# Edge first layer as products of all 128 rows, and the gate bias added by VectorE

## What was changed

The 64 features of a group already stood twice in the 128 rows of `rbf`, loaded by two DMAs. The first layer then used 64 rows at a time: two products of 64 rows (one for each half of the hidden units) for each of three parts, six per group. Now the host stores each group's features twice, one DMA brings all 128 rows, and one tile `rbs` holds the high parts in rows 0 to 63 and the low parts in rows 64 to 127. A product of all 128 rows with the high weights gives high by high plus high by low, and one with the low weights gives the rest, the low by low part among it: four products per group. The low part is now made for 64 rows alone, in place.

The second layer's bias was given to PSUM by two products of 64 rows before the gates. It is now added by VectorE: one tensor_tensor over both banks of a group (128 x 1024) from PSUM into the tile `th`, on which ScalarE's tanh then works in place. What frees the banks for TensorE is this addition, no longer the tanh.

```diff
-        rbs = [[part(fr, (4096, 10752)[k] + EG * i, EG) for k in range(2)] for i in range(2)]
-        b2r = part(fr, 11776, 2 * D)
-        pick = part(fr, 12288, P)
+        rbs = [part(fr, 4096 + EG * i, EG) for i in range(2)]
...
-                    for half in range(2):
-                        sp.dma_start(rbf[p][half * RB:(half + 1) * RB, :],
-                                     rbf_d[ds(i, 1), :, :].rearrange("a r e -> (a r) e")).then_inc(s_rbf[p], 16)
+                    sp.dma_start(rbf[p][:, :], rbf_d[ds(i, 1), :, :].rearrange("a r e -> (a r) e")).then_inc(s_rbf[p], 16)
...
-                    act.copy(rbs[p][0], rbf[p][:, :]).then_inc(s_rhi, 1)
+                    act.copy(rbs[p], rbf[p][:, :]).then_inc(s_rhi, 1)
...
                 def tanh(i, p):
-                    act.wait_ge(s_w2, (n0 + i) * 2 + 6)
-                    act.wait_ge(s_msg, n0 + i + HB - 1)
-                    act.activation(th[p].rearrange("p s d -> p (s d)"), ps[:, 2 + 4 * p:4 + 4 * p, :].rearrange("p b n -> p (b n)"),
-                                   ACT.Tanh, scale=0.5).then_inc(s_th, 1)
+                    act.wait_ge(s_zb, (n0 + i) * 2 + 6)
+                    act.activation(th[p], th[p], ACT.Tanh, scale=0.5).then_inc(s_th, 1)
...
-                    dve.tensor_tensor(rbs[p][1], rbf[p][:, :], rbs[p][0].bitcast(f32), ALU.subtract).then_inc(s_rlo, 1)
+                    q = slice(RB, P)
+                    dve.tensor_tensor(rbs[p][q, :], rbf[p][q, :], rbs[p][q, :].bitcast(f32), ALU.subtract)\
+                        .then_inc(s_rlo, 1)
...
+                def bias(i, p):
+                    dve.wait_ge(s_w2, (n0 + i) * 2 + 6)
+                    dve.tensor_tensor(th[p].rearrange("p (b s) d -> p b (s d)", b=2), ps[:, 2 + 4 * p:4 + 4 * p, :],
+                                      b2bc[:, :, :].rearrange("p s d -> p (s d)").unsqueeze(1)
+                                      .to_broadcast([P, 2, 2 * D]), ALU.add).then_inc(s_zb, 2)
...
                 def message(i, h, p):
-                    dve.wait_ge(s_th, n0 + i + 3)
+                    dve.wait_ge(s_th, n0 + i + 1)
...
                 def step(i, h, p, before=3, after=3):
 
+                    bias(i, p)
                     if after > 2:
                         rbf_low(i + 3, 1 - p)
...
                 def up(i, p):
                     pe.wait_ge(s_rlo, n0 + i + 3)
                     pe.wait_ge(s_silu, (n0 + i) * 2 + 4)
-                    for a, b in PARTS:
-                        for m in range(DC):
-                            q = slice(m * RB, (m + 1) * RB)
-                            last = mm(ps[:, m, :], W1s[b][q, m * P:(m + 1) * P], rbs[p][a][q, :],
-                                      start=(a, b) == PARTS[0], stop=(a, b) == PARTS[-1])
-                            if (a, b) == PARTS[-1]:
-                                last.then_inc(s_w1, 1)
+                    for m in range(DC):
+                        for k in range(2):
+                            last = mm(ps[:, m, :], W1s[k][:, m * P:(m + 1) * P], rbs[p], start=k == 0, stop=k == 1)
+                        last.then_inc(s_w1, 1)
 
                 def gates(i, p):
-                    pe.wait_ge(s_th, n0 + i + 1)
-                    for b in range(2):
-                        q = slice(b * RB, (b + 1) * RB)
-                        mm(ps[:, 2 + 4 * p + b, :], pick[q, :], b2r[q, :], start=True, stop=False)
                     pe.wait_ge(s_hlo, n0 + i + 2)
                     for s in range(ET):
+                        if s % 2 == 0:
+                            pe.wait_ge(s_zb, (n0 + i) * 2 + s // 2 + 1)
                         for c in range(DC):
                             for a, b in PARTS:
                                 last = mm(ps[:, 2 + 4 * p + s // 2, (s % 2) * D:(s % 2 + 1) * D],
                                           h1s[p][a][:, c, s * P:(s + 1) * P], W2s[b][:, c, :],
-                                          start=False, stop=s % 2 == 1 and c == DC - 1 and (a, b) == PARTS[-1])
+                                          start=c == 0 and (a, b) == PARTS[0], stop=c == DC - 1 and (a, b) == PARTS[-1])
```

More of the change, by code:

```diff
@@ L147, in gps_layer @@
         v_b = sb("v_b", [P, NT * 8])
-        v_c = sb("v_c", [P, 32])
+        v_c = sb("v_c", [P, NT * 8])
         ssq = sb("ssq", [P, NT * 8])
@@ L174, in gps_layer @@
         msg = [part(big, EV + ET * D * (4 + i), ET, D) for i in range(2)]
-        fr = sb("fr", [P, 12 * 1024 + 128], f32r)
+        fr = sb("fr", [P, 12 * 1024], f32r)
         h1s = [[part(fr, EG * DC * (2 * i + k), DC, EG) for k in range(2)] for i in range(2)]
-        rbs = [[part(fr, (4096, 10752)[k] + EG * i, EG) for k in range(2)] for i in range(2)]
-        b2r = part(fr, 11776, 2 * D)
-        pick = part(fr, 12288, P)
+        rbs = [part(fr, 4096 + EG * i, EG) for i in range(2)]
         W1s = [part(fr, 5120 + D * k, D) for k in range(2)]
@@ L304, in gps_layer @@
         s_w2 = sem("edge_w2_done")
+        s_zb = sem("edge_bias_added")
         s_th = sem("edge_tanh_done")
@@ L716, in _ @@
             act.wait_ge(s_par, 16 * NPAR)
-            for dst, src in ((W1s[0], W1[:, :]), (W2s[0], W2[:, :, :]), (b2r, b2bc[:, :, :].rearrange("p s d -> p (s d)"))):
+            for dst, src in ((W1s[0], W1[:, :]), (W2s[0], W2[:, :, :])):
                 act.copy(dst, src).then_inc(s_whi, 1)
@@ L724, in rbf_high @@
                 def rbf_high(i, j, p):
-                    act.wait_ge(s_rbf[p], (h0 + j + 1) * 32)
+                    act.wait_ge(s_rbf[p], (h0 + j + 1) * 16)
                     act.wait_ge(s_w1, (n0 + i) * 2 + 2)
-                    act.copy(rbs[p][0], rbf[p][:, :]).then_inc(s_rhi, 1)
+                    act.copy(rbs[p], rbf[p][:, :]).then_inc(s_rhi, 1)
                 def silu(i, p):
@@ L974, in _ @@
             dve.sem_inc(s_hlo, 1)
-            dve.sem_inc(s_th, 2)
+            dve.sem_inc(s_zb, 4)
             dve.sem_inc(s_msg, HB)
@@ L1028, in _ @@
                 if t == NT + 3:
[L1029 to L1034, removed]
+                    dve.wait_ge(s_whi, 2)
                     dve.tensor_tensor(W1s[1], W1[:, :], W1s[0].bitcast(f32), ALU.subtract)
@@ L1636 @@
         "first": np.asarray(dst)[::EG].reshape(1, NG),
-        "rbf": rbf.reshape(NG, EG, RB).transpose(0, 2, 1),
+        "rbf": np.tile(rbf.reshape(NG, EG, RB).transpose(0, 2, 1), (1, P // RB, 1)),
         "W1": L0_gnn_W1, "b1": np.asarray(L0_gnn_b1).reshape(DC, P).T, "W2": L0_gnn_W2, "b2": L0_gnn_b2,
```

## What the kernel has to compute

```python
xn = _layernorm(x)
# _L0_gnn_ref(h=xn, edge_index, rbf=edge_attr_64, ...)
gate = sigmoid(silu(rbf @ W1 + b1) @ W2 + b2)      # rbf 50000x64, W1 64x256, W2 256x256
msg = gate * h[src]
aggr = segment_sum(msg, dst)
upd = silu(concatenate([h, aggr]) @ U1 + c1) @ U2 + c2
```

## The kernel as it stood

| what | value |
|---|---|
| time, median of 3 (lowest to highest) | 1228.95 us (1226.52 to 1229.54) |
| the profiled execution's own time | 1227.31 us |
| its span | 1225.5 us |
| mean granted TensorE clock over the span | 0.961 |
| busy share PE, DVE, ACT, POOL | 91%, 62%, 54%, 70% |
| chain of waits that ended last: PE, DVE, POOL | 85%, 4%, 3% |
| lines of that chain: L1413 gates, L1424 scatter, L1399 up, L1408 bias | 24%, 15%, 7%, 3% |
| feature loads (L409) | 196 DMAs of 128 KB, 3.0 us to landing |

### Profiler output for the unedited kernel

How to read it: one execution, slowest core, us unless ns; L and a number is a source line. 1 busy time by engine, 2 the same in 40 slices (tenths; PEclk the granted TensorE clock), 3 DMA queues, 4 the chain that set the end, 5 groups by cost and what they waited for, 6 DMA issues and landing times.

```text
span 1225.5 us, 24322 instructions
## 1 busy us (share of the span) xinstructions
PE 1117.6 (91%) x8316; PEld 990.4 (81%) x8316; DVE 758.8 (62%) x1197; ACT 661.1 (54%) x1011; POOL 852.4 (70%) x781
## 2 busy tenths in 40 slices
PE   4895999999999999999999997996469999999992
PEld 2464888888888888888888887995359999999992
DVE  7765665555665555665555652675857777777770
ACT  3452656655556655556655553442027676676761
POOL 5877888888888888888878875640246676777752
PEclk9997999999999999999999998996789999999996
DMA  7211444444444444444444420222328888888864
GB/s 231 66 44 57 128 127 125 130 126 123 122 127 126 129 126 122 123 127 125 129 130 122 123 81 3 86 69 70 103 68 242 228 238 229 226 238 226 229 148 122
DMA packets 117243, 165.20 MB, mean 135 GB/s; under 512 B 16945, under 2 KB 89702, under 8 KB 117094
## 3 DMA queue, kind: packets, MB, share of 16 engines
q1 hardware_dynamic: 85494, 95.12, 25.7%
q0 software_dynamic: 31104, 68.19, 21.5%
q10 hardware_dynamic: 560, 0.79, 0.2%
HBM read 145.55 MB, written 21.68 MB: 136 GB/s over the span
## 4 chain that ended last, share of the span: by engine, by line
PE 85%; DVE 4%; POOL 3%; issue 3%; DMA 1%; SPq 1%; ACT 0%; DVEq 0%; POOLq 0%; PEld 0%; ACTq 0%; PEldq 0%
PE ps L1413 24%; PE ps L1424 15%; PE ps L1581 15%; PE ps L1593 7%; PE ps L1399 7%; PE ps L1408 3%; PE ps L1468 3%; PE ps L1340 2%; PE ps L1485 2%; PE ps L1476 1%; PE ps L1568 1%; PE ps L1349 1%; PE ps L1499 1%; PE ps L1350 1%; PE ps L1333 1%
## 5 line engine op out<-in xcount | busy, mean ns | idle before, releaser
L1413 PEld LDWEIGHTS ps<-fr 128*128 128x128 f32 x2352 | 287.1, 191 | 24.7 <-issue 24.7
L1413 PE MATMUL ps<-fr 128*128 128x256 f32 x2352 | 307.0, 287 | 0.0
L588 POOL DMA_INDIRECT big<-xn_rows,srcs x200 | 254.2, 1271 | 60.8 <-issue 60.8
L588 POOL DMA_INDIRECT hgx<-xn_rows,srcs x192 | 244.2, 1272 | 58.5 <-issue 58.5
L1082 DVE TENSOR_TENSOR fr<-h1f,fr 128x1024 fp32r<-128x1024 f32 x98 | 120.0, 1225 | 253.5 <-ACT fr L736 253.4
L733 ACT ACTIVATE h1f<-ps,b 128x512 f32<-128x512 f32 x196 | 123.9, 683 | 243.9 <-PE ps L1399 243.3
L1424 PEld LDWEIGHTS ps<-oh,big 128*128 128x128 f32 x1568 | 182.3, 191 | 35.6 <-issue 34.1
L1424 PE MATMUL ps<-oh,big 128*128 128x96 f32 x1568 | 198.0, 280 | 1.4 <-DVE big L1103 1.4
L1581 PE MATMUL ps<-fr 128*128 128x256 f32 x1536 | 191.5, 284 | 2.7 <-issue 1.4
L1581 PEld LDWEIGHTS ps<-fr 128*128 128x128 f32 x1536 | 188.1, 193 | 3.4 <-issue 1.8
L664 POOL DMA_INDIRECT out_rows<-xnT,idx x64 | 111.3, 1739 | 35.8 <-POOL idx L660 24.4
(11 more groups left out here) (196 smaller groups left out, 1406.8 us busy)
## 6 DMA issues: line engine op xcount, KB each, us to landing
big<-in_w SPq DMA_DIRECT2D x128, 256.0 KB, 4.2
rbf<-in_rbf SPq DMA_DIRECT2D x196, 128.0 KB, 3.0
big<-in_w SPq DMA_DIRECT2D x32, 512.0 KB
xn_rows<-xn SPq DMA_DIRECT2D x38, 128.0 KB, 1.7
big<-xn_rows,srcs POOLq DMA_INDIRECT x200
out<-out_rows SPq DMA_DIRECT2D x1, 3125.0 KB, 12.0
hgx<-xn_rows,srcs POOLq DMA_INDIRECT x192
out_rows<-x_nodes SPq DMA_DIRECT2D x3, 768.0 KB, 3.7
```

Source lines behind the costliest of these rows:

```text
L588: pool.indirect_dma_start(hg[i % HB][:, s, :], None, xn_d[:, :], bass.IndirectOffsetOnAxis(srcs[:, col:col + 1], 0))\
L1413: last = mm(ps[:, 2 + 4 * p + s // 2, (s % 2) * D:(s % 2 + 1) * D], h1s[p][a][:, c, s * P:(s + 1) * P], W2s[b][:, c, :], start=False, stop ...
```

## A guess before measuring

The prediction took TensorE to bound the edge stage: 0.43 us of bias products removed, the first layer from 0.89 to about 0.93, so 0.39 us less a group, 38 us over 98 groups. It forecast 1191 us, 1179 to 1207 in 8 of 10 cases.

## On the chip

Faster: a run takes 5.8% less time than it did.

| what | before | after |
|---|---|---|
| time, median of 8 runs each | 1228.37 us (1226.05 to 1229.78) | 1156.66 us (1154.74 to 1159.01) |
| ratio of after to before, 95% interval | | 0.9418 (0.9405 to 0.9431) |
| span of the profiled execution | 1225.5 us | 1158.6 us |
| mean granted TensorE clock | 0.961 | 0.956 |
| DVE busy over the span | 758.8 us (62%) | 885.5 us (76%) |

The kernel is 71.7 us faster. The gates matmuls bracket the edge stage: it was 614.5 us long and is now 546.1, 68.4 less. What follows the last gates matmul is as long as it was (492.3 and 492.7 us). The gain lies in the edge stage. (The two profiled executions are 66.9 us apart, the medians 71.7.)

A forecast was written before the change was run, and what follows sets the result against it.

The forecast's parts named there:

- TensorE sets the pace and the bias products' time is gained: Edge stage: TensorE is busy for all 550.00 us, so removing the bias products gains 0.43 us a group, all on the path.
- the first layer hardly moves, from 0.89 to about 0.93 us: First layer on TensorE: six products of 64 rows take 0.89 us a group, four of 128 rows about 0.93.
- That leaves 5.95 us a group, 0.39 less: Edge stage sum: a group goes from 6.34 us to 5.95, and 98 groups give 38 us.
- VectorE has room for the addition, so that no new wait reaches TensorE: VectorE in the edge stage: the addition of about 1.2 us fits into 2.64 us idle a group; load about 4.9 of 5.95.
- GpSimd's gathers are not held up by the addition: GpSimd in the edge stage: no further hold-up expected; four gathers of 1.25 us leave 0.95 of 5.95 us for one.
- The pace of 6.6 us: Slower case: the addition holds up another gather by 0.9 us a group, gathers set the pace, time about 1255 us.

## Afterwards

### Why the prediction had the direction right and the size wrong

**The main cause of the gain.** TensorE paid about 0.2 us, in the mean, each time it went from products of 64 rows to products of 128 or back, four times in each of 98 groups, and the change removes all four. Turning only the first layer's four products of the changed kernel back to 64 rows (same number, same columns, same waits) brought two changes a group back and took the kernel from 1156.7 to 1195.0 us, 0.39 us a group. By this price four changes cost about 0.8 us a group (an estimate, twice the 0.39), and the whole group went from 6.34 to 5.59 us, 0.75 less. The columns themselves about cancel: the bias products' went (about 0.23 us for the two side by side), and the first layer now has four products one after another (0.93 us) in place of three pairs (about 0.70), estimates from the 0.23 us of one product of 512 columns. The Trainium skill says in "TensorEngine Tiling (Array Packing)", Key Properties, that changing the tiling mode, not just the tile, drains TensorE. That products of 64 rows are such a mode is an inference; the traces agree with it, in that the weight loads start no earlier than the first matmul after a change. The drain itself they don't show.

**That TensorE sets the pace and the bias products' time is gained: right.** TensorE was busy through the stage in both kernels. Moving the bias alone gave 54.3 us, though, and the forecast had 42 for it (98 times 0.43). A group got 0.59 us shorter by it (6.34 to 5.75), and the product was the smaller part: a pair of 512 columns takes about 0.23 us (an estimate: the pace of one such product, the two being side by side). The other 0.36, of which 0.2 stood in the bias's own row, is two changes of height, as in the run that turned the first layer back (0.39).

**That the first layer hardly moves, from 0.89 to about 0.93 us: right as a row, wrong as a term.** It measured 0.93. That two 64-row products ran side by side also holds: six in 0.89 us before, whereas four that share their rows took 1.13. But the new first layer alone, dearer by 0.04 us in its own row, made the kernel 12.9 us faster, because the gates before it and the scatter after it became shorter.

**The failing step: "That leaves 5.95 us a group, 0.39 less".** The sum took away the bias products' 0.43 us, added 0.04 for the first layer, and carried the gates (3.06) and the scatter (1.96) over as if the rows beside the edited ones cost what they did before. They measured 2.96 and 1.70, 0.36 us a group, and 0.75 was gained in place of 0.39. Hence 1156.7 us and not 1191, outside the range of 1179 to 1207. The sign was in the profile before: PEld stood idle for 0.24 us before the gates and 0.36 before the scatter, both times right after a 64-row run, and nothing but "issue" ended it.

**That the cost isn't the bias in PSUM: shown.** With the bias still given by TensorE, but in products of 128 rows, the kernel took 1198.2 us against 1214.2 with 64-row ones, although the bias run itself rose from 0.43 to 0.54 us.

**That VectorE has room for the addition, so that no new wait reaches TensorE: right in the steady stage, not at its start.** The addition took 1.22 us, VectorE went to 26.6 of 30 us busy, and PE kept 30.00 of 30. What room is left is small: VectorE's idle wait before the hidden low part went from 2.64 us a group to 0.51. At the start of the stage, where VectorE also has work of the attention (`wkv`), there was no room. The addition stood ahead of the features' low part (L1069), and TensorE waited 1.75 us for that:

```profile
133.77 0.69 DVE L1069 TENSOR_TENSOR fr<-rbf,fr 64x512 fp32r<-64x512 f32 x1
134.52 1.84 PE L1397 MATMUL ps<-fr 128*128 128x512 f32 x4 [1.75 <-DVE fr L1069]
```

From the first group's gates to the fourth's it was 16.8 us before and 19.0 after, 2.3 us lost; the stage gained 70.7 us from there on and 68.4 in all.

**That GpSimd's gathers are not held up by the addition: right, and better than argued.** The forecast only argued that a hold-up would fit into the group. The pace of 6.6 us that it set against this doesn't follow from its rows: four gathers of 1.25 us and 0.9 make 5.9, and with the 1.33 us by which they were already stretched before (1.93 and 1.30 us for two of them in place of 0.95), 7.2. Measured were 5.59 us a group. At the start of the edge stage of the kernel after, gathers start under the addition (L1078) and take their normal 0.94 and 0.95 us, while one that starts under the message (L1092, two operands in SBUF) takes 1.30. In the whole stage 18 gathers start under the addition, and all take 0.94 or 0.95 us. From the timeline, POOL and DVE:

```profile
123.58 1.22 DVE L1078 TENSOR_TENSOR big<-ps,b2bc 128x1024 f32<-128x1024 f32 x1 [0.43 <-PE ps L1407]
132.52 1.22 DVE L1078 TENSOR_TENSOR big<-ps,b2bc 128x1024 f32<-128x1024 f32 x1 [0.26 <-DVE wkv L1061]
136.11 1.22 DVE L1092 SCALAR_TENSOR_TENSOR big<-big 128x1024 f32<-128x1024 f32 x1
...
124.27 0.94 POOL L585 DMA_INDIRECT hgx<-xn_rows,srcs  x1 [0.30 <-issue]
133.39 0.95 POOL L585 DMA_INDIRECT hgx<-xn_rows,srcs  x1 [0.30 <-issue]
136.85 1.30 POOL L585 DMA_INDIRECT big<-xn_rows,srcs  x1 [0.30 <-issue]
```

The Trainium skill, "GPSIMD Engine Reference", Specifications, names contention with VectorE instructions that have two SBUF inputs; the addition has one in PSUM and one in SBUF, and these rows agree.

**Whether the two halves add up: yes, in the edge stage.** The bias alone and the first layer alone gave 67.2 us of the 71.7. In their traces the gates matmuls bracket 559.6 us (117.7 to 677.3) and 601.1 us (119.1 to 720.2), 54.9 and 13.4 less than the 614.5 before, together 68.3 of the 68.4 us. The 4.5 us between the medians need no effect of the two together: the halves ran beside a kernel before that took 1.2 us less, and the intervals of their two ratios are each about 5 us wide.

**What stays open.** It wasn't tested how the 0.2 us divides between draining the products before a change and loading the first weights behind it.

### What to carry to other kernels

Count how often TensorE changes between products of 64 and 128 rows, and price each change from the neighbours' rows too: here about 0.2 us, nearly as much as a product of 512 columns (0.23). A small product of another height costs time in the rows beside it as well as in its own (with the two bias products gone a group lost their 0.43 us and 0.16 more beside them), so padding it to 128 rows can win even when its own row gets longer (0.43 to 0.54 us here, and 16 us gained). A run of weight loads that starts together with its first matmul, after an idle gap with no wait that explains it, is the sign to look for. The profile may call such a gap "issue", or name an instruction that only happened to end inside it.

### What the runs showed of the hardware that was not expected

- A change of product height cost about 0.2 us: 0.39 us a group for two changes, with the products' number, columns and waits unchanged. Between runs of the same height the next weights were loaded up to 0.24 us ahead.
- A gather that starts under a VectorE instruction with two SBUF operands ends about 0.82 us after that instruction's end (136.85 + 1.30 against 136.11 + 1.22), and one that starts under an addition from PSUM isn't held: 0.94 us. In the edge stage of the kernel after, 192 gathers start under the message or the hidden low part, and each ends 0.80 to 0.83 us after that instruction, however early it started. In the steady stage the profile shows GpSimd no wait in either kernel but the 0.30 us before each gather; the two that are stretched in each group fill it, so that four gathers take 6.34 us before and 5.59 after. Unstretched they are 1.25 us apart (0.95 and the gap of 0.30), so 5.0 us a group.
- Twenty-four gates products of 256 columns took 2.86 us (0.119 each) where the bias products of 128 rows stood ahead of them, and 2.96 in the changed kernel. Behind those bias products the gates' weight loads start 0.23 us before their first matmul (400.81 against 401.04), in the changed kernel 0.03 (401.39 against 401.42), so part of the loading moves into the row before; bias and gates together are 3.40 us, close to 2.96 and two products of 0.23. Why the loads start earlier there wasn't tested.
